# A graph network kernel on one core: the nodes stage with its steps overlapped, its transposes paired and its loop unrolled

**Trace summary.** One profiled execution on the slowest core, in us unless ns is written; L12 is line 12 of the kernel. 1 busy time (PEld: TensorE's weight loads), 2 busy tenths in 40 slices (PEclk: granted clock), 3 DMA queues, 4 the chain that ended last, 5 costly groups with the idle time before them and its releaser, 6 DMA issues. The chain is left out here.

```text
span 11347.2 us, 232069 instructions
## 1 busy us (share of the span) xinstructions
PE 7401.2 (65%) x59805; PEld 5933.9 (52%) x59806; DVE 5957.9 (53%) x18225; ACT 2279.0 (20%) x7946; POOL 7635.7 (67%) x7653
## 2 busy tenths in 40 slices
PE   4777733333333333333366665999999999999999
PEld 3666621111122222222255554888888888888885
DVE  6999953333333333333499985444444444444443
ACT  1000001111111111111277751111111111111111
POOL 3666637777777777777755531777777777777771
PEclk9999965555555555555555555555555555555555
DMA  6500022222222222222244432333333333333321
GB/s 246 235 0 0 0 50 78 77 77 79 77 77 77 77 77 77 77 77 77 75 110 111 110 94 79 89 86 86 86 86 86 86 85 86 86 86 86 86 82 34
DMA packets 627617, 950.45 MB, mean 84 GB/s; under 512 B 202831, under 2 KB 381213, under 8 KB 627329
## 3 DMA queue, kind: packets, MB, share of 16 engines
q1 hardware_dynamic: 427582, 640.84, 19.8%
q0 software_dynamic: 200000, 309.20, 9.6%
HBM read 690.33 MB, written 259.09 MB: 84 GB/s over the span
## 5 line engine op out<-in xcount | busy, mean ns | idle before, releaser
L1251 POOL DMA_INDIRECT tables<-a_half,src_i x3125 | 3069.1, 982 | 1271.1 <-issue 945.2
L853 POOL DMA_INDIRECT moved<-tables,place x3125 | 3067.7, 982 | 1083.8 <-issue 934.9
L815 PE MATMUL ps_rows<-tables,dst_hot 128*128 x10830 | 808.2, 240 | 2625.0 <-ACT tables L844 1513.1
L815 PEld LDWEIGHTS ps_rows<-tables,dst_hot 128*128 128x128 bf16 x10830 | 668.9, 125 | 2968.9 <-issue 2926.4
L1372 PE MATMUL ps_msum<-tables,src_cols 128*128 128x64 f32 x6250 | 1498.0, 427 | 0.0
L1372 PEld LDWEIGHTS ps_msum<-tables,src_cols 128*128 128x128 f32 x6250 | 1380.5, 329 | 136.6 <-issue 136.6
L1276 DVE TENSOR_TENSOR src_cols<-ps_pre,tables 128x640 f32<-128x640 f32 x625 | 515.1, 824 | 1736.3 <-DMA tables<-a_half,src_i 1732.6
L843 ACT ACTIVATE tables<-ps_rows,edge_cols 128x64 f32<-128x64 f32 x3125 | 707.3, 318 | 3357.0 <-DMA moved<-tables,place 3220.5
L779 DVE CAST place<-place_f 128x5 int32<-128x5 f32 x625 | 109.9, 176 | 2110.4 <-DMA moved<-tables,place 2107.0
L564 POOL TENSOR_TENSOR tables<-hi_hot,edge_cols 128x490 f32<-128x490 bf16 x625 | 853.6, 1366 | 472.3 <-DVE hi_hot L573 472.3
L1353 ACT ACTIVATE src_cols<-src_cols 128x640 f32<-128x640 f32 x625 | 460.5, 737 | 3511.0 <-DVE src_cols L1276 3447.0
(11 more groups left out here) (229 smaller groups left out, 10100.8 us busy)
## 6 DMA issues: line engine op xcount, KB each, us to landing
dst_rows<-in_dst SPq DMA_DIRECT2D x625, 320.0 KB
tables<-moved SPq DMA_DIRECT2D x723, 162.5 KB, 2.2
moved<-sums SPq DMA_DIRECT2D x180, 650.0 KB, 9.0
m_dst_rows<-in_dst SPq DMA_DIRECT2D x625, 160.0 KB
moved<-tables,place POOLq DMA_INDIRECT x3125
tables<-a_half,src_i POOLq DMA_INDIRECT x3125
b_rows<-b_half SPq DMA_DIRECT2D x625, 48.0 KB
base_rows<-tile_bases SPq DMA_DIRECT2D x625, 2.9 KB
```

The lines of the kernel that those rows point to most:

```text
L815: last = pe.matmul(ps_rows[:, h, j * D:(j + 1) * D], dst_hot[:, slot, j * P:(j + 1) * P], cols(parts, win * (3 * D) + i * D, D), start=beg ...
L853: pool.indirect_dma_start(out=moved[:, :], out_offset=bass.IndirectOffsetOnAxis(ap=place[:, s, j:j + 1], axis=0), in_=rows[:, s, j, :], in ...
L1251: pool.indirect_dma_start(out=a_rows[:, s, j, :], out_offset=None, in_=a_dram[:, :], in_offset=bass.IndirectOffsetOnAxis(ap=src_i[:, s, j: ...
```

**Old kernel.**

| | us |
|---|---|
| median of three runs | 11367.97 |
| lowest, highest | 11355.69, 11370.47 |
| span of the profiled execution, first to last instruction | 11347.2 |
| TensorE busy in it | 7401.2 |
| VectorE busy | 5957.9 |
| ScalarE busy | 2279.0 |
| GpSimd busy | 7635.7 |

**Computes.**

```python
def _L0_gnn_ref(x, edge_index, edge_weight, W, b):
    ...
    deg = jax.ops.segment_sum(w, row, num_segments=N)
    ...
    norm_w = dinv[row] * w * dinv[col]
    agg = jax.ops.segment_sum(norm_w[:, None] * x[col], row, num_segments=N)
    return agg @ W.T + b

def _L1_gnn_ref(x, edge_index, edge_attr, W1, b1, W2, b2, W_ih, b_ih, W_hh, b_hh):
    ...
    m = jnp.concatenate([x[src], x[dst], edge_attr], axis=-1)
    m = jax.nn.relu(m @ W1.T + b1) @ W2.T + b2
    aggr = jnp.zeros_like(x).at[dst].add(m)
    ...
    return (1.0 - z) * n + z * x
edge_index = jnp.stack([src, dst])
x = _layernorm(x + _L0_gnn_ref(x, edge_index, edge_weight, L0_gnn_W, L0_gnn_b), axis=-1)
x = _layernorm(x + _L1_gnn_ref(x, edge_index, edge_weight1, ...), axis=-1)
```

**Modification.** The steps of `nodes` are all written out, in a new order. `agg` and `x_new` are transposed in pairs of tiles, 128 x 128 (`turn_pairs`; the seventh tile alone), into PSUM tensors of their own, `ps_agg` and `ps_x`. Even tiles then lie on partitions 0 to 63 of `aggT` and `xT`, odd ones on 64 to 127 (`half_of`), where a second copy of `W_T` and `W1_T` stands, made in `weights` by loading W and the two halves of W1 twice, side by side, and transposing them at once. Products of even tiles write one bank (two for a and b), those of odd tiles another. So VectorE's reads of `ps_z` and `ps_ab`, and ScalarE's copies, take two instructions where there was one, and xT goes to DRAM in two transfers. All waits are on constants.

```diff
+def half_of(j):
+    return slice(j % 2 * D, j % 2 * D + D), slice(j // 2 * P, j // 2 * P + P)
...
-        W_T = sb("W_T", [D, D], F32)
-        W1_T = sb("W1_T", [D, 2 * HD], F32)
+        W_T = sb("W_T", [P, D], F32)
+        W1_T = sb("W1_T", [P, 2 * HD], F32)
...
-        loads = [(W_s[:, :], W), (W1_s[:, :], W1), (W2_s[:, :], W2),
+        halves = W1[:, 0:2 * D].rearrange("h (a c) -> h a c", a=2)
+        loads = [(W_s[:, 0, :], W), (W_s[:, 1, :], W), (W1_s[:, :], W1), (W1_d[:, :, 0, :], halves), (W1_d[:, :, 1, :], halves), (W2_s[:, :], W2),
...
+def turn_pairs(pe, ps, tile, ident):
+    for i in range(PAIRS):
+        width = min(2, UB - 2 * i) * D
+        last = pe.transpose(ps[0:width, i * P:(i + 1) * P], tile[:, 2 * i:min(2 * i + 2, UB), :].rearrange("p a b -> p (a b)"), ident[:, :])
+    return last
+
+def copy_pairs(act, out, ps):
+    act.activation(out[:, 0:UB // 2 * P], ps[:, 0:UB // 2 * P], ACT.Copy)
+    return act.activation(out[0:D, UB // 2 * P:], ps[0:D, UB // 2 * P:], ACT.Copy)
...
+            def normalise(m):
...
+                for i in range(2):
+                    last = dve.tensor_tensor(z[:, i::2, :], ps_z[:, i, 0:PAIRS - i, :], b_b[:, :].unsqueeze(1).to_broadcast([P, PAIRS - i, D]), ALU.add)
+                last.then_inc(z_read, 1)
...
+            aggregate(0)
+            aggregate(1)
+            for m in range(NU):
+                normalise(m)
+                if m > 0:
+                    split_b(m - 1)
+                if m + 2 < NU:
+                    aggregate(m + 2)
+            split_b(NU - 1)
...
+            copy(0)
+            for m in range(NU):
...
                 act.activation(std[:, :], mv[:, :, 1], ACT.Sqrt, bias=eps[:, 0:1]).then_inc(rooted, 1)
+                if m + 1 < NU:
+                    copy(m + 1)
+                if m > 0:
+                    copy_a(m - 1)
                 act.wait_ge(x_turned, m + 1)
...
+                copy_pairs(act, xT[:, s, :], ps_x).then_inc(x_copied, 1)
+            copy_a(NU - 1)
...
+                last = turn_pairs(pe, ps_x, x_new[:, s, :, :], ident)
                 last.then_inc(x_turned, 1)
+                if m + 1 < NU:
+                    project(m + 1)
                 wait(pe, a_copied, m)
+                wait(pe, b_read, m)
                 pe.wait_ge(x_copied, m + 1)
                 for j in range(UB):
-                    last = pe.matmul(ps_ab[:, j, :], xT[:, s, j * P:(j + 1) * P], W1_T[:, :], start=True, stop=True)
+                    last = pe.matmul(ps_ab[:, j % 2, j // 2, :], xT[half_of(j)[0], s, half_of(j)[1]], W1_T[half_of(j)[0], :], start=True, stop=True)
                 last.then_inc(halves, 1)
+                if m + 2 < NU:
+                    turn(m + 2)
```

More of the change, by code:

```diff
@@ L1047, in then @@
                     instruction.then_inc(chain, 1)
-                    wait_alone(dve, chain, m * steps + n, passed)
+                    dve.wait_ge(chain, m * steps + n)
                 return then
@@ L1078, in body, with split_b @@
                 then(dve.reciprocal(rstd[:, :], std[:, :]))
-                wait(dve, stored[s], use * 64)
+                wait(dve, stored[s], m // 2 * 80)
                 dve.tensor_tensor(x_new[:, s, :, :], z[:, :, :], rstd[:, :].unsqueeze(2).to_broadcast([P, UB, D]), ALU.mult).then_inc(normed, 1)
-                if is_within(m, 1):
-                    aggregate(m + 1)
+            def split_b(m):
+                s = m % 2
                 dve.wait_ge(halves, m + 1)
                 wait(dve, b_split, m)
-                dve.tensor_tensor(b_f[:, :, :], ps_ab[:, 0:UB, HD:], b1_b[:, :].unsqueeze(1).to_broadcast([P, UB, HD]), ALU.add).then_inc(b_read, 1)
+                for i in range(2):
+                    last = dve.tensor_tensor(b_f[:, i::2, :], ps_ab[:, i, 0:PAIRS - i, HD:], b1_b[:, :].unsqueeze(1).to_broadcast([P, PAIRS - i, HD]), ALU.add)
+                last.then_inc(b_read, 1)
                 dve.wait_ge(b_read, m + 1)
+                wait(dve, stored[s], m // 2 * 80)
                 split_bf16(dve, in_chain(split_chain, m, 3), b_f[:, :, :], b_rest[:, :, :], [b_out[:, s, :, i, :] for i in range(3)], b_split)
-            over_steps(dve, body)
+            dve.memset(no_rows[:, :], 0.0).then_inc(pad_made, 1)
+            aggregate(0)
[7 more added lines that the diff above has]
+            split_b(NU - 1)
         @block.scalar
@@ L1097, in copy, with copy_a @@
                 wait(act, projected, m)
-                act.activation(aggT[:, :], ps_T[0:D, 0:UB * P], ACT.Copy).then_inc(copied, 1)
+                copy_pairs(act, aggT[:, :], ps_agg).then_inc(copied, 1)
+            def copy_a(m):
+                s = m % 2
+                act.wait_ge(b_read, m + 1)
+                wait(act, stored[s], m // 2 * 80)
+                for i in range(2):
+                    last = act.activation(a_out[:, s, i::2, :], ps_ab[:, i, 0:PAIRS - i, 0:HD], ACT.Copy)
+                last.then_inc(a_copied, 1)
@@ L1114, in _ @@
-            over_steps(act, body)
+                wait(act, stored[s], m // 2 * 80)
+                copy_pairs(act, xT[:, s, :], ps_x).then_inc(x_copied, 1)
+            copy_a(NU - 1)
         @block.tensor
         def _(pe):
-            def project(m):
-                wait(pe, x_copied, m)
[L1121 to L1127, removed]
-                last.then_inc(projected, 1)
@@ L1130, in _, with turn @@
-            project(0)
-            def body(m, s, use):
-                wait_alone(pe, normed, m + 1, passed)
-                for j in range(UB):
-                    last = pe.transpose(ps_T[0:D, j * P:(j + 1) * P], x_new[:, s, j, :], ident[:, :])
+            def turn(m):
+                pe.wait_ge(made, m + 1)
+                wait(pe, copied, m)
+                last = turn_pairs(pe, ps_agg, agg[:, :, :], ident)
+                last.then_inc(turned, 1)
+            def project(m):
+                pe.wait_ge(copied, m + 1)
+                wait(pe, z_read, m)
+                for j in range(UB):
+                    last = pe.matmul(ps_z[:, j % 2, j // 2, :], aggT[half_of(j)], W_T[half_of(j)[0], :], start=True, stop=True)
+                last.then_inc(projected, 1)
@@ L1150, in body @@
+            sp.wait_ge(pad_made, 1)
+            sp.dma_start(b_dram[NW * P:NB_ROWS, :], no_rows[:, :]).then_inc(pad_stored, 16)
+            for m in range(NU):
+                s = m % 2
                 nodes_of = bass.ds(m * (UB * P), UB * P)
```

90 lines of the change are left out of this document (47 added, 43 removed).

**Estimate beforehand.** A chain through several engines bounded nodes; after the change VectorE would, at 13.02 us a step. Loop 104.6 us less, start 1 and tail 1 less, weights 1.9 more: net 104.7 less, 11263 us, range 11248 to 11300.

**Effect.** Run time went down by 1.1%.

Faster, by more than forecast. The changed kernel takes 11237.28 us (median of four runs, 11234.66 to 11239.45) beside 11367.38 for the kernel before: 130.1 us less, ratio 0.9886 with a 95% interval of 0.9872 to 0.99. A second comparison on another chip gave 0.9881 [0.9864, 0.9897], 11194.64 beside 11331.23 us, so the extra gain was no accident of one chip.

What follows compares the result with a forecast made beforehand.

**What to carry to other kernels.**

In a chain on one engine, look at what stands between the wait and the instruction: a semaphore increment there costs 0.11 us each time, and ahead of the wait nothing; a second wait there costs nothing that can be seen. When a term is taken from rows of the old kernel, go through the diff for everything that stood in those gaps, and price each edit that looks like tidying by rows that have it and rows that don't. And when an engine becomes the bound, its gaps are the kernel's time: what cost nothing under the old bound is the first thing to price under the new one.

**What was not expected of the hardware.**

**A wait parted from its instruction by an increment costs 0.11 to 0.12 us**; a bare met wait none that can be seen (gap 0.03).

**GpSimd slows some instructions of VectorE.** Elementwise instructions with both inputs in SBUF took 1.36 for 0.62 us and 1.96 for 1.09, in the rows above, beside GpSimd instructions of the same kind. One with an input in PSUM did not, and neither did a cast with its one input in SBUF (L687, 1.08 us with GpSimd at work for 0.95 of it, in the kernel with only the aggregate moved).

**The granted clock rose for moments.** Nodes had 0.50 in the earlier trace rows, the 1.2 GHz level, all through. After the change, with TensorE idle for 3.3 to 3.8 us ahead of x_new and about 1 us ahead of agg in each step, it was 1.00, the 2.4 GHz level, around the transposes of agg in every second step from the third on. Ahead of the ones in these rows TensorE had worked from 6843.86 to 6850.27 and then waited 1.01 us:

```profile
6847.00:6851.00 4.00, 3.26 (x14) 2.32 (x12) 3.86 (x6) 0.00 (x0) 0.00 (x0) 0.62 0.73 209
6851.00:6852.00 1.00, 0.66 (x4) 0.39 (x4) 0.97 (x4) 0.00 (x0) 0.00 (x0) 1.00 0.91 327
```

There four transposes take 0.66 us. In the steps between, with the same work ahead of them, they take 1.11. The Trainium skill, TensorE: Matmul & The Clock Gate, Part 1, has sustained work release the throttle; here the clock stayed at 0.50 through messages, with TensorE busy for 3747.11 us of 4014, and rose in nodes with 94.09 of 146, though 174.40 of 276, much the same share, had not raised it before. It moved no time that can be seen: steps with and without it take 11.85 to 11.86 us, since TensorE was not the bound.

**The gathers' pace differs from run to run by 1%.** 3125 gathers took between 3985.9 and 4042.4 us in the profiles of this study, in no order that follows the edits; the changed kernel alone had 4026.1 and 3996.1. An edit worth under 20 us is better read from its stage than from the time. What sets the pace stays open.
